# Softmax shift and normalisation of the bias network moved from VectorE to GpSimd, sum and reciprocal joined in one step

### What does this kernel compute?

```python
pos = grid_q[:, :, None, :] - grid_kv[:, None, :, :]
bias = jnp.sign(pos) * jnp.log1p(jnp.abs(pos))
bias = jax.nn.relu(bias @ cpb_w1 + cpb_b1)          # 2 -> 128
bias = jax.nn.relu(bias @ cpb_w2 + cpb_b2)          # 128 -> 128
bias = (bias @ cpb_w3 + cpb_b3).reshape(b, GROUPS, H * W, Hd * Wd)
sim = jnp.einsum('bhid,bhjd->bhij', qh, kh) + bias  # 1024 queries, 64 keys
attn = jax.nn.softmax(sim, axis=-1)
out = jnp.einsum('bhij,bhjd->bhid', attn, vh)
```

### Which lines change?

The shift (logits plus the negative maximum) and the product with the reciprocal sum, both 128 x 512 in fp32, are issued by POOL: after it has built `xr` of step 6 and of step 9 of the next unit. The reciprocal follows the sum at once in DVE's step 6. DVE has no piece left in steps 4 and 7. For the last unit both follow all `xr` on POOL.

```diff
-                    def shift(r):
-                        dve.wait_ge(max_done, r)
+                    def find_sum(r):
+                        dve.wait_ge(exp_done, r)
                         if r >= 2:
                             dve.wait_ge(normed, r - 1)
-                        nc.vector.tensor_tensor(prob[:, :, :], logits[:, :, :], negm[:, :, None].to_broadcast([P, 8, J]),
-                                                ALU.add).then_inc(shifted, 1)
-
-                    def find_sum(r):
-                        dve.wait_ge(exp_done, r)
                         nc.vector.tensor_reduce(psum_[:, :], prob[:, :, :], X, ALU.add).then_inc(sum_done, 1)
-
-                    def norm(r):
                         dve.wait_ge(sum_done, 2 * r - 1)
                         nc.vector.reciprocal(psum_[:, :], psum_[:, :]).then_inc(sum_done, 1)
-                        dve.wait_ge(sum_done, 2 * r)
-                        if r >= 2:
-                            dve.wait_ge(turned_back, r - 1)
-                        nc.vector.tensor_tensor(probn[:, :, :], prob[:, :, :],
-                                                psum_[:, :, None].to_broadcast([P, 8, J]), ALU.mult
-                                                ).then_inc(normed, 1)
...
-                            if m == SHIFT:
-                                shift(r)
                             if m == SUM:
                                 find_sum(r)
-                            if m == NORM:
-                                norm(r)
...
                     find_max(UNITS)
-                    shift(UNITS)
                     find_sum(UNITS)
-                    norm(UNITS)
                     copy_out(UNITS)
 
                 @block.gpsimd
                 def _(pool):
+                    def shift(r):
+                        pool.wait_ge(max_done, r)
+                        if r >= 2:
+                            pool.wait_ge(normed, r - 1)
+                        nc.gpsimd.tensor_tensor(prob[:, :, :], logits[:, :, :], negm[:, :, None].to_broadcast([P, 8, J]),
+                                                ALU.add).then_inc(shifted, 1)
+
+                    def norm(r):
+                        pool.wait_ge(sum_done, 2 * r)
+                        if r >= 2:
+                            pool.wait_ge(turned_back, r - 1)
+                        nc.gpsimd.tensor_tensor(probn[:, :, :], prob[:, :, :], psum_[:, :, None].to_broadcast([P, 8, J]),
+                                                ALU.mult).then_inc(normed, 1)
+
                     for s in range(ALL_STEPS):
...
+                        if r > 0 and m == SHIFT + 2:
+                            shift(r)
+                        if r > 0 and m == NORM + 2:
+                            norm(r)
+                    shift(UNITS)
+                    norm(UNITS)
```

### What did one profiled run look like?

The page is one execution under the profiler, slowest core; times in us unless marked ns, Lnnn a source line. Parts: engine busy times, 40 slices in busy tenths (PEclk is TensorE's granted clock), DMA queues, the critical chain, the costliest instruction groups (busy, mean ns, idle before and its releaser), DMA issues. The chain is left out here.

```text
span 3386.8 us, 51067 instructions
## 1 busy us (share of the span) xinstructions
PE 3314.3 (98%) x18742; PEld 2015.7 (60%) x18742; DVE 2530.6 (75%) x3107; ACT 2131.9 (63%) x2821; POOL 745.5 (22%) x691
## 2 busy tenths in 40 slices
PE   6999999999999999999999999999999999999999
PEld 3555555555555555555555555554688866674676
DVE  6788888888888888888888888887533345663664
ACT  5677777777777777777777777775222224551553
POOL 1222222222222222222222222222011102230232
PEclk8999999999999999999999999999999999999999
DMA  2000000000000000000000000000100000001010
GB/s 83 6 2 1 2 2 1 2 1 2 2 1 2 1 2 2 1 2 1 2 2 1 2 1 2 1 1 20 68 25 25 13 17 22 20 20 44 20 38 26
DMA packets 24949, 40.90 MB, mean 12 GB/s; under 512 B 12049, under 2 KB 16657, under 8 KB 23697
## 3 DMA queue, kind: packets, MB, share of 16 engines
q1 hardware_dynamic: 24720, 37.80, 3.9%
HBM read 20.62 MB, written 4.59 MB: 7 GB/s over the span
## 5 line engine op out<-in xcount | busy, mean ns | idle before, releaser
L767 DVE SCALAR_TENSOR_TENSOR h1l<-p,h1h 128x1024 fp32r<-128x1024 f32 x1024 | 1205.3, 1218 | 269.4 <-ACT h1h L696 269.1
L696 ACT ACTIVATE h1h<-p 128x1024 fp32r<-128x1024 f32 x1024 | 995.0, 1023 | 494.5 <-PE p L602 494.3
L848 POOL TENSOR_TENSOR xr<-col_x,col_y 128x512 bf16<-128x512 bf16 x512 | 533.9, 1043 | 1773.7 <-PE p L602 1701.7
L614 PE MATMUL ring<-h1h,w2h 128*128 128x512 f32 x2048 | 861.9, 421 | 0.4 <-ACT h L702 0.4
L616 PE MATMUL ring<-h1h,w2l 128*128 128x512 f32 x2048 | 801.4, 391 | 0.0
L615 PE MATMUL ring<-h1l,w2h 128*128 128x512 f32 x2048 | 800.7, 391 | 0.0
L775 DVE TENSOR_SCALAR h<-ring,small 128x512 f32<-128x512 f32 x1024 | 717.8, 741 | 27.6 <-PE ring L616 27.6
L702 ACT ACTIVATE h<-ring,small 128x512 f32<-128x512 f32 x1024 | 704.7, 690 | 20.6 <-PE ring L616 18.0
L614 PEld LDWEIGHTS ring<-h1h,w2h 128*128 128x128 f32 x2048 | 384.0, 188 | 493.2 <-issue 428.3
L626 PE MATMUL sim<-h,small 128*32 128x512 f32 x4096 | 545.5, 605 | 0.0
L616 PEld LDWEIGHTS ring<-h1h,w2l 128*128 128x128 f32 x2048 | 384.8, 188 | 88.6
(11 more groups left out here) (173 smaller groups left out, 2734.8 us busy)
## 6 DMA issues: line engine op xcount, KB each, us to landing
raw<-in_w SPq DMA_DIRECT2D x16, 512.0 KB, 4.5
xs<-in_x SPq DMA_DIRECT2D x4, 1024.0 KB, 9.1
qhl<-qlo SPq DMA_DIRECT2D x16, 256.0 KB, 4.0
khh<-khh SPq DMA_DIRECT2D x16, 256.0 KB, 4.5
kll<-kll SPq DMA_DIRECT2D x16, 256.0 KB, 5.0
out<-xs SPq DMA_DIRECT2D x16, 256.0 KB, 2.0
ao<-in_qkw SPq DMA_DIRECT2D x1, 2048.0 KB, 8.1
ow<-in_ow SPq DMA_DIRECT2D x1, 1024.0 KB, 14.3
```

What stands on the lines that cost most here:

```text
L614: nc.tensor.matmul(o, w2h[:, :], h1h[:, u, cols], start=True, stop=False)
L696: nc.scalar.activation(h1h[:, 2 * (s % 2) + jb, :], p1[:, jb, :], ACT.Relu).then_inc(hi_done, 1)
L767: nc.vector.scalar_tensor_tensor(out=h1l[:, u, :], in0=p1[:, jb, :], scalar=0.0, in1=h1h[:, u, :].bitcast(fp32), op0=ALU.max, op1=ALU.subt ...
L848: nc.gpsimd.tensor_tensor(xr[:, s % 2, :, :], col_x[:, r % 2, m, :][:, None, :].to_broadcast([P, HH // 2, WW]), col_y[:, r % 2, m, :][:, : ...
```

### What were the times without the change?

| | |
|---|---|
| median of 3 runs | 3388.75 us (3388.34 to 3388.87) |
| profiled execution, its own time | 3388.56 us |
| its span | 3386.8 us |
| granted PE clock, mean | 0.993 |
| PE busy | 3314.3 us, 98% |
| DVE busy | 2530.6 us, 75% |
| ACT busy | 2131.9 us, 63% |
| POOL busy | 745.5 us, 22% |

### What did the forecast say?

PE was taken to set the pace in the bias network's steps, with DVE slack in regular ones. The terms -6.6 + 1.5 = -5.1 us, a little less for the reciprocal, gave 3384 us, 3381.5 to 3389 in 8 of 10 cases.

### Faster or slower?

Change in run time: -0.14%.

The changed kernel takes 3384.68 us (median of 22 runs, 3380.38 to 3386.11), the kernel before beside it 3388.73 us (22 runs). The ratio is 0.9986, with a 95% interval of 0.9979 to 0.9992. The profiled execution took 3383.24 us with a span of 3381.4 us.

The account below looks back on a forecast made before the run.

Parts of the forecast that it names:

- Each piece delays PE by 0.22 us: Two steps of each overlapped unit: DVE's shift, or reciprocal and product, delay PE 0.22 us each; moving gains at most 6.6.
- The reciprocal fits behind the sum: DVE's step with the sum: reciprocal (0.19 us) plus sum (0.675), together about 0.9 us, should leave the step regular.
- GpSimd has the time: POOL in overlapped units: products of about 1.33 us fit 3.2 us idle; later inputs up to 3.6 us late, nothing waits.
- The tail, +1.5 us: Last unit's bare chain: shift and product about 1.33 us each on POOL against 0.69 on DVE, plus hand-overs: +1.5 us.
- The sum of -5.1 us: Whole kernel: -6.6 us in overlapped units plus 1.5 us for the last unit, giving 3384 us.
- The rival: Overlapped steps: POOL's fp32 operations hold up DVE's remainders about 1.3 us each; with slower tail, about 3395 us; chance of slower 0.09.

### Why was the prediction right?

The main cause of the measured outcome: the softmax of a unit (one image and head) runs on VectorE while the bias network's steps for the next unit go on. In the 15 units that have a next one, VectorE's shift and its product met GpSimd's building of the next input and were stretched from 0.69 to 1.26 and 1.04 us. That was more than VectorE could make up (it idles for 0.60 us in a regular step, and work of up to 0.91 us in the same place cost nothing), and it held up PE's first layer twice a unit. The change takes both pieces out, a unit goes from 140.50 to 140.03 us, and these units gain 6.73 us; the tail, the last unit's softmax with nothing beside it, gives 0.78 back, and TensorE's lower clock level in later stretches some more, so that 4.05 us are left (3388.73 to 3384.68).

- **Each piece delays PE by 0.22 us, 6.6 us in all.** Right. With the shift alone moved a unit took 140.27 us, with the product alone 140.30, with both 140.03; the sum over the units was 6.73 us. In the first overlapped unit only 0.10 us came out, which was not followed.
- **The reciprocal fits behind the sum.** Right: a unit took 140.03 us with it there, as it did with all pieces kept on VectorE and the reciprocal left with the product.
- **GpSimd has the time.** Right: the inputs pushed back started 2.1 and 2.3 us late (1093.02 in place of 1090.94, and 1106.08 in place of 1103.75, counted back in steps of 4.27 us) where up to 3.6 was forecast, and PE wanted them 4.9 and 4.7 us after they were done; the steps stayed at 4.27 us.
- **The tail, +1.5 us.** Right in kind, too large: it measured 0.78, and 7.65 us came back when the last unit's two pieces were returned to VectorE. The mis-sized term is the price on GpSimd. It was put at 1.33 us, half of a 128x1024 operation of 2.66 us, and measured 1.04. Half of a longer operation's time, from another stage, was no good price.
- **The sum of -5.1 us.** The stage itself, units and tail, gave -5.95 us. The total came to -4.05 through a term that the prediction had not: the work after the stage took 2.60 us longer in the profiled execution. In the groups of matmuls at 2760 and 2811 us of the changed kernel PE ran at the lower clock level for longer (6.74 against 5.15 us, and 1.97 and 4.34 against 1.09 and 3.60). Start-up, 2.05 us shorter in the same execution, is not the change's either. That 3384.68 us lies so near the forecast of 3384 is in part luck: the stage alone would have given about 3382.8 us, and a tail priced 0.72 us too high stood in for part of a loss that was not foreseen. With the last unit's pieces on VectorE the kernel took 3381.68 us, and with one pass of VectorE more in its tail, 0.62 us, it took 3384.09; half of those runs had a mean granted clock of 0.992 in place of 0.993. So the length of the tail, and not GpSimd's part in it, probably brings most of the later loss. The two kernels ran on different chips, and on the second the kernel before had 0.992 more often too (9 of 19 runs against 3 of 31), so this is not shown. Why so small a shift brings the lower level is open.
- **The rival, that GpSimd's longer operations hold up VectorE's remainders (what rounding takes off the first layer's output), for about 3395 us.** It did not happen. (What it named, no gain, 0.2 us in 15 units and 1.5 us in the tail, adds up to about 3393 us.) The remainders that ran beside the shift on GpSimd (pair at 1091.95, shift 1092.02 to 1093.07) took their usual time:

```profile
1091.95 2.36 DVE L767 SCALAR_TENSOR_TENSOR h1l<-p,h1h 128x1024 fp32r<-128x1024 f32 x2
```

That the two engines disturb each other, from which this rival was argued, was the cause of the old loss, and the prediction saw the number (1.265 against 0.692) without using it for that. All pieces kept on VectorE, but issued ahead of the relus of their step, when GpSimd is not reading, took 0.68 and 0.69 us, and the kernel 3382.27 us: the gain of the units without moving anything, and without the tail's price.

The Trainium skill, SBUF — State Buffer (Who interferes with whom; Summary: rules for kernel authors), has the rule behind both observations: a VectorE instruction with two SBUF inputs contends with a GpSimd instruction that reads SBUF, and the second to issue is blocked until the first finishes, while one with at most one SBUF input, outside the modes that use both ports, does not contend. The trace agrees but for 0.15 us each time, by which the stretch is less than such a block would give: the shift and the product read two tiles of SBUF and were stretched by 0.57 and 0.35 us where they met 0.72 and 0.49 us of an input; the sum (0.67 us beside an input) and the remainders (one input from PSUM, 2.36 us a pair beside the shift) were not.

### What carries over to other kernels?

When an operation has two durations in one kernel, see what ran beside the longer one before moving it to another engine: here a new place in VectorE's own order gave 3382.27 us, and the move to GpSimd 3384.68 (from the first maximum to the last copy-out 2093.28 and 2094.11 us). Where a pipelined loop ends in a bare chain, keep that chain on the faster engine, even if the loop's pieces are moved. And add up differences of some microseconds by stages from the traces: the total of the same kernel spreads over 6 us with the granted clock, while a unit, apart from the first and the last, repeated to 0.06 us.

### What was unexpected of the hardware?

- The stretch of a two-input operation of VectorE was 0.15 us less than the time for which it met GpSimd's operation, both times (0.72 to 0.57, 0.49 to 0.35).
- GpSimd's product of 128x512 took 1.04 us in fp32, as long as its sum of the same size in bf16 (1.04), and 0.69 on VectorE: a ratio of 1.5.
- A kernel with a tail 0.62 us longer had a median 2.4 us higher, with the clock's lower level in more of its runs; they ran on two chips, so the tail is not shown to be the cause. In windows of 1 us within the slow groups of matmuls the granted clock is 0.50, and 1.00 after them: 1.2 and 2.4 GHz. The Trainium skill, TensorE: Matmul & The Clock Gate (Part 1: The HAM clock gate), names these two levels and says that the same kernel gets a different number of slow matmuls from run to run. The two traces of the changed kernel differ a little in this way (6.74 and 6.51 us for the first group); over the traces of all kernels here the same work after the last copy-out took 1033.8 to 1036.9 us.
